# Zero products ahead of the loads, two units of Q ahead of the first scores, and Q's second sum moved from GpSimd to VectorE

### Which function is being tuned?

```python
# per core: src is [2048, 1024], H = 8 heads of 128, blocks of 64 tokens
def attn(src):
    q, k, v = src @ Wq + bq, src @ Wk + bk, src @ Wv + bv
    # inside each block of 64 tokens and each head
    probs = softmax(q @ k.T * 128 ** -0.5)
    return (probs @ v) @ Wo + bo
x = layernorm(src + attn(src))
x = layernorm(x + x @ sign(weight).T)
```

### Which lines change?

- VectorE writes zeros to 512 columns of `probsT`, and TensorE multiplies them 22 times into a PSUM bank before its first wait for loads.
- ScalarE runs one exponential on a 128x1 tile before its first copy.
- TensorE does units 0 and 1 of `q1_rest` before the scores of group 0, the other six after them; ScalarE's order of copies and exponentials follows.
- The eight sums of Q's halves for group 1 leave GpSimd. VectorE does them after the first three attention outputs of group 0 (three, three and two). The loads of `x` into slots 4 to 7 and six of the eight first `add_bo` wait for them; `add_bo(0)` and `add_bo(1)` wait for the fourth normalised probabilities.

```diff
 def pe_program(e):
+    e.wait_ge(s_zero, 1)
+    for i in range(22):
+        e.matmul(pb[7][:, :], prT[:, 0:128], prT[:, 0:512],
+                 start=True, stop=True)
...
     k0()
+    q1_rest_of(0, 2)
     for s in range(4):
         scores(0, s)
-    q1_rest_of()
+    q1_rest_of(2, 8)
...
 # ScalarE
+    e.wait_ge(s_eps, 1)
+    e.activation(first[:, :], epsq[:, :], AF.Exp)
...
-    for s in range(4):
-        q1_rest_out(2 * s)
-        q1_rest_out(2 * s + 1)
-        exp(s)
+    q1_rest_out(0)
+    q1_rest_out(1)
+    q1_rest_out(2)
+    exp(0)
+    q1_rest_out(3)
+    exp(1)
+    q1_rest_out(4)
+    q1_rest_out(5)
+    exp(2)
+    q1_rest_out(6)
+    q1_rest_out(7)
+    exp(3)
...
 # VectorE
+    def q1_out(j):
+        e.wait_ge(s_ps, 4)
+        e.wait_ge(s_aq1, j + 1)
+        got_q_half(e, 1, j)
+        e.scalar_tensor_tensor(
+            q_fm[:, j * GTOK:(j + 1) * GTOK], q1_rest[j], 1.0,
+            q_half[1][j], op0=ALU.mult, op1=ALU.add).then_inc(s_dq1, 1)
...
+    e.memset(prT[:, 0:512], 0.0).then_inc(s_zero, 1)
...
     ao_out(t)
+    for j in range(3):
+        q1_out(j)
     ao_out(t + 1)
+    for j in range(3, 6):
+        q1_out(j)
     ao_out(t + 2)
+    for j in range(6, 8):
+        q1_out(j)
+    e.wait_ge(s_dq1, 8)
     ln1(t)
...
 # SyncE, ahead of the loads of x into slots 4 to 7
-    e.wait_ge(s_gq1, 8)
+    e.wait_ge(s_dq1, 8)
...
 # GpSimd
-    e.wait_ge(s_ps, 4)
-    for j in range(8):
-        e.wait_ge(s_aq1, j + 1)
-        got_q_half(e, 1, j)
-        e.tensor_tensor(
-            q_fm[:, j * GTOK:(j + 1) * GTOK], q1_rest[j], q_half[1][j],
-            ALU.add).then_inc(s_gq1, 1)
     e.wait_ge(s_bo, 16)
-    for t in range(NX):
+    e.wait_ge(s_prb, 4)
+    add_bo(0)
+    add_bo(1)
+    e.wait_ge(s_dq1, 8)
+    for t in range(2, NX):
         add_bo(t)
```

More of the change, by code:

```diff
@@ L93, in build_program @@
         epsq = sb("eps_sq", [128, 1], F32)
+        first = sb("act_first", [128, 1], F32)
         rs1 = sb("rsum1", [128, 2 * NT], F32)
@@ L138, in build_program @@
         s_aqh, s_dqh = sem("act_q_half"), sem("dve_q_half")
-        s_aq1, s_gq1 = sem("act_q1_rest"), sem("pool_q1")
+        s_aq1, s_dq1 = sem("act_q1_rest"), sem("dve_q1")
         s_sub, s_prb, s_dpt = sem("dve_sub"), sem("dve_probs"), sem("dve_probsT")
@@ L143, in build_program @@
         s_eps, s_dve, s_bn = sem("dve_eps"), sem("dve_step"), sem("dve_bn_parts")
+        s_zero = sem("dve_zeros")
         s_ident, s_xb = sem("pool_ident"), sem("pool_x_bo")
@@ L172, in got_q @@
             elif g == 1:
-                e.wait_ge(s_gq1, j + 1)
+                e.wait_ge(s_dq1, j + 1)
             else:
@@ L260, in vq01, with q1_rest_of @@
                             q_mm(0, j, kk, j)
-            def q1_rest_of():
-                for j in range(8):
+            def q1_rest_of(j0, j1):
+                for j in range(j0, j1):
                     if j < 4:
@@ L1090, in gp_program @@
             load_xt(2)
-            e.wait_ge(s_ps, 4)
-            for j in range(8):
-                e.wait_ge(s_aq1, j + 1)
-                got_q_half(e, 1, j)
-                e.tensor_tensor(
-                    q_fm[:, j * GTOK:(j + 1) * GTOK], q1_rest[j], q_half[1][j],
-                    ALU.add).then_inc(s_gq1, 1)
-            e.wait_ge(s_bo, 16)
-            for t in range(NX):
+            e.wait_ge(s_bo, 16)
+            e.wait_ge(s_prb, 4)
[3 more added lines that the diff above has]
+            for t in range(2, NX):
                 add_bo(t)
```

### Where does the old version spend its time?

The page is one execution under the profiler, slowest core; times in us unless marked ns, Lnnn a source line. Parts: engine busy times, 40 slices in busy tenths (PEclk is TensorE's granted clock), DMA queues, the critical chain, the costliest instruction groups (busy, mean ns, idle before and its releaser), DMA issues.

```text
span 329.7 us, 5824 instructions; the slowest of 8 cores (328.0 to 329.7 us)
## 1 busy us (share of the span) xinstructions
PE 301.7 (92%) x1957; PEld 145.3 (44%) x1992; DVE 182.2 (55%) x360; ACT 135.2 (41%) x235; POOL 68.7 (21%) x65
## 2 busy tenths in 40 slices
PE   0599999998979999999999999999999999999990
PEld 0134444444434455444454455544444544544550
DVE  0033429714891765796033565669436678848564
ACT  0042400012633797364333256465324675413850
POOL 7900000501999700145000000050220000000000
PEclk9999999999998999999999999999999999999998
DMA  5999999999997250564000000521600010220014
GB/s 37 177 163 143 162 169 179 174 180 267 168 158 262 24 108 0 193 173 146 2 1 2 0 0 2 188 68 66 192 2 0 2 64 1 99 95 0 3 68 188
DMA packets 9532, 32.37 MB, mean 98 GB/s; under 512 B 1184, under 2 KB 1184, under 8 KB 9120
## 3 DMA queue, kind: packets, MB, share of 16 engines
q0 software_dynamic: 5040, 16.78, 30.5%
q1 hardware_dynamic: 4464, 15.22, 13.8%
HBM read 38.29 MB, written 8.39 MB: 142 GB/s over the span
## 4 chain that ended last, share of the span: by engine, by line
PE 87%; issue 5%; DVE 3%; DMA 3%; ACT 1%; DVEq 0%; POOL 0%; ACTq 0%; POOLq 0%
PE pb L290 19%; PE pb L406 17%; PE pb L446 16%; PE pb L198 9%; PE pb L323 8%; PE pb L207 7%; PE pb L280 4%; DMA wv_sb<-wv 3%; PE pb L419 2%; PE pb L383 2%; PE pb L346 2%; PE pb L362 1%; DVE ssum L778 1%; DVE xr L862 1%; DVE smax L763 0%
## 5 line engine op out<-in xcount | busy, mean ns | idle before, releaser
L1050 POOL TENSOR_TENSOR xr<-xr,bo_rows 128x1024 f32<-128x1024 f32 x16 | 38.4, 2415 | 110.3 <-DMA xr<-x 110.3
L406 PE MATMUL pb<-wo_sb,ao_sb 128*128 128x512 bf16 x248 | 56.2, 379 | 0.9 <-issue 0.6
L446 PE MATMUL pb<-swt_sb,rc_fm 128*128 128x512 bf16 x241 | 55.1, 379 | 0.4
L536 ACT ACTIVATE k_fm<-pb,bcol_sb 128x512 bf16<-128x512 f32 x28 | 18.9, 686 | 64.8 <-PE pb L280 32.9
L290 PE MATMUL pb<-x_fm,wk_sb 128*128 128x512 bf16 x185 | 43.8, 389 | 0.9 <-issue 0.5
L198 PE MATMUL pb<-wv_sb,x_fm 128*128 128x512 bf16 x126 | 30.1, 397 | 13.0 <-DMA wv_sb<-wv 12.3
L406 PEld LDWEIGHTS pb<-wo_sb,ao_sb 128*128 128x128 bf16 x256 | 24.3, 98 | 28.1 <-issue 0.2
L804 DVE SCALAR_TENSOR_TENSOR ao_sb<-pb,bcol_sb 128x512 bf16<-128x512 f32 x32 | 20.6, 685 | 27.6 <-PE pb L383 27.4
L446 PEld LDWEIGHTS pb<-swt_sb,rc_fm 128*128 128x128 bf16 x248 | 23.7, 98 | 26.2
L841 DVE SCALAR_TENSOR_TENSOR xr<-pb,negmean,xr 128x512 f32<-128x512 f32 x30 | 22.4, 750 | 17.1 <-PE pb L446 17.1
L593 ACT ACTIVATE sq_out<-xr,negmean 128x1024 bf16<-128x1024 f32 x16 | 18.4, 1148 | 29.1 <-DVE rc_tm L830 29.1
(11 more groups left out here) (72 smaller groups left out, 303.9 us busy)
## 6 DMA issues: line engine op xcount, KB each, us to landing
y<-xr SPq DMA_DIRECT2D x15, 512.0 KB, 2.8
xr<-x SPq DMA_DIRECT2D x12, 512.0 KB, 4.5
x_fm<-xt POOLq DMA_DIRECT2D x8, 256.0 KB, 19.5
wv_sb<-wv POOLq DMA_DIRECT2D x8, 256.0 KB, 18.2
wq_sb<-wq POOLq DMA_DIRECT2D x4, 512.0 KB, 27.8
wk_sb<-wk POOLq DMA_DIRECT2D x4, 512.0 KB, 44.1
wo_sb<-wo POOLq DMA_DIRECT2D x1, 2048.0 KB, 61.3
xr<-x POOLq DMA_DIRECT2D x4, 512.0 KB, 22.3
```

Of the source, the lines that this page charges most:

```text
L406: mm = e.matmul(pb[j % 4][:, :], ao[:, s * D + kk * 128: s * D + (kk + 1) * 128], wo[:, kk * D + hf * 512: kk * D + (hf + 1) * 512], start ...
L446: mm = e.matmul(pb[j % 4][:, :], rcf[:, s * D + kk * 128: s * D + (kk + 1) * 128], swt[:, kk * D + hf * 512: kk * D + (hf + 1) * 512], sta ...
L536: e.activation(dst[:, j * GTOK:(j + 1) * GTOK], pb[j if g == 0 else j % 4][:, :], AF.Identity, bias=bcol[:, b0 + j:b0 + j + 1], scale=1.0) ...
L1050: e.tensor_tensor(xr[:, sl * D:(sl + 1) * D], xr[:, sl * D:(sl + 1) * D], bob[:, :], ALU.add).then_inc(s_xb, 1)
```

### How fast was the old version?

| | |
|---|---|
| median of 3 runs | 331.45 us |
| profiled execution: its own time | 331.27 us |
| its span, slowest core (core 6) | 329.7 us |
| spans of the 8 cores | 328.0 to 329.7 us |
| mean granted TensorE clock, both dies | 0.991 |
| TensorE busy | 301.7 us (92%) |
| VectorE busy | 182.2 us (55%) |
| ScalarE busy | 135.2 us (41%) |
| GpSimd busy | 68.7 us (21%) |
| TensorE's share of the chain that ended last | 87% |

### Faster or slower?

Run time went down by 1.8%.

The changed kernel takes 325.86 us (median of 4 runs, 325.47 to 326.71), beside 331.79 us before on the same chip (4 runs, 331.36 to 332.13). The ratio is 0.9821, 95% interval 0.9804 to 0.9838: 5.9 us faster, between 5.4 and 6.5 us. The profiled execution took 326.71 us, the slowest of the four; its slowest core (core 1) took 325.2 us.

The account below looks back on a forecast made before the run. TensorE was taken to bound both touched stages apart from a few short waits. Start 1.2 + 0.6, softmax of group 0 4.6, later waits 0.6, less 0.3 for the sums: 6.7 us gained, so 324.8 us, range 322.3 to 328.3.

Parts of the forecast that it names:

- a fixed 1.74 us beside Q's sums: Softmax of group 0: a probability product takes 0.69 us alone, 1.74 us while GpSimd adds Q's halves; three of four stretched.
- The zeros and the early exponential: Start: zeros spend TensorE's slow time before the first weights, 1.2 us; early table load removes the first copy's wait, 0.6 us.
- The worry that the clock falls again behind the zeros: Start: zeros that speed up end near 9 us, and the idle stretch behind them may slow TensorE again.
- Two units of Q: Softmax of group 0: two units of Q fill TensorE's wait of 1.2 us for K.
- The softmax was to end 4 us earlier: Group 0: fourth product ends some 4 us earlier, removing about 2 us of waits and 1.4 us of slow clock.
- Later small waits: Later in the kernel: fine waits shrink, adding 0.6 us of gain.
- The eight sums on VectorE: Between attention outputs: eight sums of 0.7 us, where VectorE has room; some may overlap bias additions; cost 0.3 us.
- The feared case: All eight sums take 1.74 us beside GpSimd, 14 us delaying attention outputs and first layernorm; 333 us; chance of slower 0.03.

### Why was the prediction right, and where its sizes were off?

The measured gain is 5.9 us, 325.86 us against 331.79 us before; 6.7 us had been predicted, to 324.8 us.

The main cause, worth about half of the gain by itself, is that GpSimd no longer works beside VectorE's softmax of group 0. Before the change the last three of the four products that normalise the probabilities took 1.74 us each, now all four take 0.69 us, and TensorE no longer waits for them. Two runs show it from both sides. With the sums of Q's halves and the bias additions put back on GpSimd at their old places, and the rest of the change kept, the kernel took 332.02 us, 0.3% slower than before the change (330.92 us beside it); with the move of these sums to VectorE and the later bias additions alone it took 328.09 us, 0.9% faster (331.11 us beside it). That it is contention and no dependence is shown by a run in which GpSimd did the same additions into scratch that nothing reads: the products that began while they ran took 1.09 and 1.72 us, those after them 0.69 us. The Trainium skill, page "GPSIMD Engine Reference", section "Specifications", says that GpSimd shares its SBUF interfaces with VectorE and that VectorE's instructions in a 2-port performance mode or with two SBUF inputs contend with it. The trace agrees: the product reads probabilities and reciprocals from SBUF and is stretched, while the subtraction of the maximum, of the same size but reading PSUM, stays at 0.69 us beside the same additions.

How long a product is stretched comes out of the traces too. Over all groups and cores of the eight profiled kernels 248 products were stretched, and every one ended 0.54 to 0.56 us after the end of the GpSimd addition that was running when it started. So the product doesn't run slowly: it is held until that one addition ends, and 0.69, 1.09, 1.74 and 2.81 us differ only in how much of the addition was left. The prediction had priced it as a fixed 1.74 us beside Q's sums against 0.69 us alone. That size was right for this kernel by timing: its product of 0.69 us ran beside GpSimd too, but started 0.13 us before a sum ended, and the last of the three stretched ones was held by a bias addition and not by a sum, so starting the bias additions later was part of the cure.

Point by point:

- The zeros and the early exponential were to bring 1.8 us. Right: 1.5 us on the mean core, and 1.8 us on the mean of the four profiled kernels with 22 zeros, which differ by up to 1 us among themselves. Without the zeros it was 0.7 us, so the table load ahead of the first copy gives 0.7 us (0.6 had been counted) and the zeros 0.7 to 1.1 us (1.2 had been counted); whether the zeros' part reaches the end of the kernel is not resolved. The worry that the clock falls again behind the zeros was real: on three of eight cores the zeros end 2.7 to 3.1 us before the weights land, the granted clock falls to 0.50 for most of the next 4 us, and 64 products take 15.75 us instead of 14.37 us. With 30 zeros no core fell. The other cores are held by the loads instead, up to 1.1 us at a time, once the engine is warm; that had not been counted.
- Two units of Q were to fill TensorE's wait of 1.2 us for K. Right, 1.3 us.
- The softmax was to end 4 us earlier, so that 2 us of waits and 1.4 us of slow clock go. Right: counted from the first scores, the fourth product ends 4.0 us earlier on the mean core, and 2.3 us of waits and 0.9 us of clock went. The clock fell to 0.50 on only four of the eight cores before, 1.7 us on each; the slowest core, which sets the time, was one of them.
- Later small waits were to shrink by another 0.6 us. This step failed, in sign: behind the fourth attention output 0.8 us of the gain was lost instead (5.9 us ahead there, 5.1 us at the end). The same contention came up elsewhere: in group 2 the bias addition now covers the first probability product, which takes 1.9 to 2.5 us instead of 0.7 to 1.5 us, and about 0.95 us of the gain is lost there. With the move of the sums and the later bias additions alone, 0.1 us was lost there. The prediction had looked at GpSimd's additions only in the stage that the change touches, and had not asked where the bias additions of the later groups would fall. Why that addition comes 1.7 us later beside TensorE than before (7.5 us behind the first scores of group 2 instead of 5.8 us, on core 2) was not tried.
- The eight sums on VectorE were to cost 0.3 us. About right: 0.2 us are lost between the fourth attention output and the first product with the signs, though that the sums cost them was not tried. The first sum took 2.45 us, held by a bias addition, the other seven 0.68 us each, and TensorE waited for none of them. The feared case, 14 us of sums and 333 us, didn't come, because six of GpSimd's eight bias additions wait for all eight sums, so that GpSimd is idle beside the last seven.

What each part is worth depends on the others: the move of the sums and bias additions alone gives 3.0 us, all others without it lose about 1 us, together they give 5.9 us. Q's two units and the earlier exponentials let GpSimd's additions start earlier, so that with the sums on GpSimd the large bias additions reach the third product (2.81 us) as well; TensorE then waited 3.7 us, and the clock fell on all eight cores. The share of the new order by itself was not run; 5.9 less the 3.0 of the sums and the unresolved 1.3 of the zeros would leave about 1.6 us for it and the exponential together, an estimate across runs on different chips.

### What carries over to other kernels?

Look at one VectorE operation across the trace: if the same shape takes 0.69 us in one place and 1.74 us in another, look at what GpSimd does at that moment, and move its work out of stretches where VectorE is on TensorE's chain. Don't price the stretch with one number: here it was what was left of the one GpSimd addition under way, so a long addition costs more than a short one, and an equal product that starts as one ends costs nothing. Time such changes together: the new order, the zeros and the exponential lost about 1 us without the move of GpSimd's work and added 2.9 us on top of it. And look through all later stages for a place where the moved or delayed work now meets VectorE. An idle stretch of TensorE can cost its length and then a stretch at half clock.

### What did the runs show of the hardware?

- The slow clock behind an idle stretch differs from core to core in the same run. In the changed kernel idle stretches of 2.7 to 3.1 us ahead of the first weights were followed by it on three cores, those of 1.4 to 2.2 us on the other five were not. The length alone doesn't decide it: in the other runs with 22 zeros, stretches of 2.2, 2.3, 2.5 and 2.5 us were followed by it, and others of 2.3 and 2.7 us were not. In the softmax of the kernel before, a wait of 1.6 us and one of 0.4 us, close together, brought it on four cores of eight.
- The granted clock of the profile can say 1.00 while the engine is slow: the first 4.3 us of products held 11 and the next 18 to 21, both at a recorded 1.00, in the kernel before and in the one without zeros.
- Zeros warm the engine as real data do: on core 1 the first 4.3 us of zeros hold 12 products, and the rest of the 22 are done in the next 2.4 us.
- A VectorE product (128x512, bf16, two SBUF inputs) that starts while a GpSimd addition runs ends 0.55 us after that addition, whatever its start: 248 of 248 stretched products. So it took up to 1.74 us beside additions of 128x512, which last 1.27 us, and up to 2.87 us beside those of 128x1024, which last 2.35 us. VectorE's sums (two float32 inputs, 128x512) were held in the same way, 40 of 40.
- The hold goes both ways: the GpSimd addition behind the held product takes 1.73 us instead of 1.27, or 2.80 instead of 2.35 us.
- VectorE's subtraction of the mean (float32, 128x1024), which reads one tensor and one column, was held too: 0.75 us alone, up to 2.9 us beside bias additions.
